# Fused cross-attention and mixture-of-experts layer: sync-queue transfers spread over the frame, probability blocks turned at the end of VectorE's half in three buffers

### What does this kernel compute?

```python
# B, S, D = 128, 64, 128; 16 heads of 64; all arrays fp32
lat = layer_norm(_layernorm(x)); kv_in = concat([layer_norm(ctx), lat], axis=1)   # 64 + 64 keys a batch
q = (lat @ Wq) * 64 ** -0.5;  k = kv_in @ Wk;  v = kv_in @ Wv                      # by heads
alphas = softmax(where(mask == 0, -inf, q @ k.T))       # 64 queries x 128 keys, by batch and head
x = x + (alphas @ v) @ Wo
xt = _layernorm(x)
scores = sigmoid(xt @ gate_w)                           # 8 experts, the best 2 kept and normalised
dense = normalised top-2 scores, zero elsewhere
h = silu(xt @ w1[e]) * (xt @ w3[e]);  routed = sum_e dense[:, e] * (h @ w2[e])
x = x + (silu(xt @ ws1) * (xt @ ws3)) @ ws2 + routed
```

### What was edited?

Three things are done. The transfers other than the blocks' move to other halves: mask from half 0 to 1, residual from 1 to 2, output from 0 to 3, the gates' store from half 5 to halves 5 and 6, their load from half 6 to half 0 of the next frame, and the keys from half 0 to half 7 of the frame before. VectorE turns the block of its own half behind cT_lo, where it turned the block of the half before behind the reciprocal. The turned blocks have three buffers, not two. The sync queue follows: in half e it stores block e and loads block e-1, where it stored e-1 and loaded e-2.

```diff
--- before.py
+++ after.py
@@ -73,7 +73,7 @@
         probs = [sb(f"probs{n}", [P, P // QUAD, PAIRS, QUAD]) for n in range(4)]
         denom = [sb(f"denom{n}", [P, PAIRS]) for n in range(4)]
         rdenom = [sb(f"rdenom{n}", [P, PAIRS]) for n in range(4)]
-        probsT = [sb(f"probsT{n}", [P, PAIRS * P]) for n in range(2)]
+        probsT = [sb(f"probsT{n}", [P, PAIRS * P]) for n in range(3)]
         probsT_dram = [nc.dram_tensor(f"probsT_dram{n}", [P, PAIRS * P], fp32, kind="Internal").ap() for n in range(3)]
         pT = [sb(f"pT{n}", [P, PAIRS * P]) for n in range(3)]
 
@@ -325,7 +325,7 @@
                 n = s % 3
                 sp.wait_ge(probsT_ready, s + 1)
                 after(sp, pT_loaded[n], 64 * (s // 3))
-                sp.dma_start(probsT_dram[n], probsT[s % 2][:, :]).then_inc(probsT_stored[n], 16)
+                sp.dma_start(probsT_dram[n], probsT[n][:, :]).then_inc(probsT_stored[n], 16)
 
             def load_probs(s):
                 n = s % 3
@@ -340,35 +340,36 @@
                 i = 2 * j + p
                 for k in range(HALVES):
                     e = HALVES * i + k
+                    if has_half(e - 0):
+                        store_probs(e - 0)
                     if has_half(e - 1):
-                        store_probs(e - 1)
-                    if has_half(e - 2):
-                        load_probs(e - 2)
-                    if k == 0 and has(j, p, -1, NG - 3):
-                        load_kv(j, p + 2)
+                        load_probs(e - 1)
+                    if k == 0 and has(j, p, 3, NG + 1):
+                        sp.wait_ge(gates_stored, 64 * (i - 2))
+                        after(sp, h_routed_done, NT * (i - 3))
+                        for a in range(2):
+                            sp.dma_start(gates[FH * a:FH * (a + 1), :, :],
+                                         gates_dram.rearrange("(r a) t -> a r t", a=2)[a, :, :].partition_broadcast(FH)
+                                         ).then_inc(gates_loaded, 16)
+                    if k == 1 and has(j, p, -1, NG - 3):
                         load_mask(j, p + 2)
-                    if k == 0 and has(j, p, 4, NG + 2):
-                        store_out(i - 1)
-                    if k == 1 and has(j, p, 0, NG - 1):
+                    if k == 2 and has(j, p, 0, NG - 1):
 
                         after(sp, x1_step, 3 * (i - 2) + 1)
                         sp.dma_start(x_res[p][:, :, :],
                                      x.rearrange("b s d -> (b s) d")[bass.ds(GT * i, GT), :].rearrange("(t q) d -> q t d", q=P)
                                      ).then_inc(x_res_loaded[p], 16)
-                    if k == 5 and has(j, p, 2, NG):
+                    if k == 3 and has(j, p, 4, NG + 2):
+                        store_out(i - 1)
+                    if k in (5, 6) and has(j, p, 2, NG):
 
                         sp.wait_ge(gate_step, GATE_STEPS * (i - 1))
                         after(sp, gates_loaded, 32 * (i - 2))
-                        for a in range(P // QUAD):
+                        for a in (0, 1) if k == 5 else (2, 3):
                             sp.dma_start(gates_dram.rearrange("e (t a q) -> e t a q", t=TT, a=P // QUAD)[:, :, a, :],
                                          g_denseT[QUAD * a:QUAD * a + E, :, :]).then_inc(gates_stored, 16)
-                    if k == 6 and has(j, p, 2, NG):
-                        sp.wait_ge(gates_stored, 64 * (i - 1))
-                        after(sp, h_routed_done, NT * (i - 2))
-                        for a in range(2):
-                            sp.dma_start(gates[FH * a:FH * (a + 1), :, :],
-                                         gates_dram.rearrange("(r a) t -> a r t", a=2)[a, :, :].partition_broadcast(FH)
-                                         ).then_inc(gates_loaded, 16)
+                    if k == 7 and has(j, p, -2, NG - 4):
+                        load_kv(j, p + 3)
                 if i == NG + 2:
                     store_out(i)
 
@@ -678,13 +679,6 @@
                         dve.wait_ge(exp_done, PAIRS * (e + 1))
                         after(dve, probs_ready, e - 3)
                         nc.vector.reciprocal(rdenom[n][:, :], denom[n][:, :]).then_inc(rdenom_ready, 1)
-                    if has_half(e - 1):
-                        c = e - 1
-                        dve.wait_ge(probs_ready, c + 1)
-                        if c >= 2:
-                            dve.wait_ge(probsT_stored[(c - 2) % 3], 16 * ((c - 2) // 3 + 1))
-                        nc.vector.transpose(probsT[c % 2][:, :], probs[c % 4][:, :, :, :].rearrange("p c r k -> p (c r k)")
-                                            ).then_inc(probsT_ready, 1)
                     if k == (7 if i < LAST else 4) and has(j, p, 3, NG + 1):
                         dve.wait_ge(y_in_psum, i - 2)
                         after(dve, out_stored[1 - p], 16 * (j + (p - 3) // 2))
@@ -716,6 +710,12 @@
                         nc.vector.tensor_tensor(cT_lo[g % 2][:, kl % 4, kl // 4, :], C_ps[c % 2][:, :],
                                                 cT_hi[g % 2][:, kl % 4, kl // 4, :].bitcast(fp32),
                                                 ALU.subtract).then_inc(cT_lo_ready, 1)
+                    if has_half(e):
+                        c = e
+                        dve.wait_ge(probs_ready, c + 1)
+                        after(dve, probsT_stored[c % 3], 16 * (c // 3))
+                        nc.vector.transpose(probsT[c % 3][:, :], probs[c % 4][:, :, :, :].rearrange("p c r k -> p (c r k)")
+                                            ).then_inc(probsT_ready, 1)
                     if k in (3, 4) and i < LAST:
                         gate_part({3: 6, 4: 11}[k])
                     if k == x1_half(i) and has(j, p, 1, NG):
```

### Where does the old version spend its time?

The page is one execution under the profiler, slowest core; times in us unless marked ns, Lnnn a source line. Parts: engine busy times, 40 slices in busy tenths (PEclk is TensorE's granted clock), DMA queues, the critical chain, the costliest instruction groups (busy, mean ns, idle before and its releaser), DMA issues.

```text
span 1152.1 us, 28179 instructions
## 1 busy us (share of the span) xinstructions
PE 1083.4 (94%) x7720; PEld 941.8 (82%) x7720; DVE 926.4 (80%) x4095; ACT 792.1 (69%) x2924; POOL 615.2 (53%) x717
## 2 busy tenths in 40 slices
PE   6899999999999999999999999999999999999976
PEld 6788887888888788888888888888888888888755
DVE  3878887888887788888888888778888788888756
ACT  4887777776777677777776677776777776777631
POOL 5555555555555455555555555555555555554421
PEclk9999999999999999999999999999999999999979
DMA  5455455555455555455555555555455555545531
GB/s 153 141 165 155 152 169 161 163 153 154 150 170 155 162 147 159 145 172 161 171 155 154 154 158 170 168 152 149 137 168 168 168 151 154 155 149 163 157 117 33
DMA packets 248717, 176.81 MB, mean 153 GB/s; under 512 B 29424, under 2 KB 215408, under 8 KB 248560
## 3 DMA queue, kind: packets, MB, share of 16 engines
q1 hardware_dynamic: 247376, 173.96, 50.8%
q10 hardware_dynamic: 1184, 1.05, 0.3%
HBM read 103.35 MB, written 71.56 MB: 152 GB/s over the span
## 4 chain that ended last, share of the span: by engine, by line
SPq 26%; PE 24%; DVE 21%; DMA 11%; issue 11%; ACT 5%; POOL 0%; DVEq 0%; POOLq 0%; ACTq 0%
SPq L335 13%; DMA pT<-probsT_dram 9%; SPq L363 6%; PE bank L860 5%; PE bank L873 4%; PE bank L815 4%; PE bank L817 3%; PE bank L816 3%; SPq L328 3%; DVE logits L671 3%; DVE probsT L686 3%; ACT probs L557 3%; SPq L369 3%; DVE h L704 2%; DVE g_eq L603 2%
## 5 line engine op out<-in xcount | busy, mean ns | idle before, releaser
L453 POOL TENSOR_TENSOR probs<-probs,rdenom 128x512 f32<-128x512 f32 x256 | 266.4, 1041 | 405.0 <-DVE rdenom L680 400.4
L557 ACT ACTIVATE probs<-logits,neg_max 128x128 f32<-128x128 f32 x1024 | 398.7, 396 | 0.9 <-DVE neg_max L671 0.9
L873 PEld LDWEIGHTS bank<-kvT,tT 128*128 128x128 f32 x2048 | 268.8, 192 | 120.3 <-issue 106.8
L860 PE MATMUL bank<-pT,kv_f 128*128 128x512 f32 x512 | 269.3, 607 | 44.2 <-DMA pT<-probsT_dram 43.9
L873 PE MATMUL bank<-kvT,tT 128*128 128x128 f32 x2048 | 270.7, 275 | 0.0
L716 DVE TENSOR_TENSOR cT_lo<-bank,cT_hi 128x512 fp32r<-128x512 f32 x256 | 175.2, 685 | 83.8 <-ACT cT_hi L527 83.7
L671 DVE CUSTOM_DVE_ANT_0 logits<-bank,mask_add 128x128 f32<-128x128 f32 x1024 | 232.6, 282 | 6.1 <-PE bank L873 5.9
L527 ACT CAST cT_hi<-bank 128x512 fp32r<-128x512 f32 x256 | 150.0, 586 | 113.1 <-PE bank L860 112.5
L557 ACT ACTIVATION_READ_ACCUMULATOR probs<-logits,neg_max 128x1 f32 x1024 | 197.6, 193 | 0.0
L512 ACT ACTIVATE h_tanh<-bank 128x256 f32<-128x256 f32 x160 | 61.6, 385 | 180.7 <-PE bank L817 178.3
L686 DVE STREAM_TRANSPOSE probsT<-probs 128x512 f32<-128x512 f32 x256 | 176.0, 688 | 0.7 <-issue 0.5
(11 more groups left out here) (102 smaller groups left out, 1996.4 us busy)
## 6 DMA issues: line engine op xcount, KB each, us to landing
probsT_dram<-probsT SPq DMA_DIRECT2D x256, 256.0 KB, 2.4
pT<-probsT_dram SPq DMA_DIRECT2D x1024, 64.0 KB, 2.2
gates<-gates_dram SPq DMA_DIRECT2D x62, 256.0 KB, 4.2
kv_raw<-in_ctx SPq DMA_DIRECT2D x32, 128.0 KB, 2.8
kv_raw<-in_x SPq DMA_DIRECT2D x32, 128.0 KB, 2.9
mask_raw<-in_mask_BxS_ik SPq DMA_DIRECT2D x32, 128.0 KB, 3.4
x_res<-in_x SPq DMA_DIRECT2D x32, 128.0 KB, 2.7
out<-out_sb SPq DMA_DIRECT2D x32, 128.0 KB, 3.0
```

The costliest lines, as they stand in the source:

```text
L453: nc.gpsimd.tensor_tensor(by_pair, by_pair, rdenom[n][:, :].unsqueeze(2).unsqueeze(3).broadcast_to([P, PAIRS, P // QUAD, QUAD]), ALU.mult) ...
L557: nc.scalar.activation(probs[c % 4][:, :, r, :], logits[c % 2][:, r, :].rearrange("p (c k) -> p c k", k=QUAD), ACT.Exp, bias=neg_max[c % 2 ...
L860: nc.tensor.matmul(C_ps[c % 2][:, :], kv_f[g % 3][:, kl % 4, :], pT[c % 3][:, :], start=True, stop=True).then_inc(C_in_psum, 1)
L873: last = nc.tensor.matmul(S_ps[c % 2][:, P * r:P * (r + 1)], tT[:, kl % 4, hd:hd + 2, :], kvT[g % 2][:, kl % 4, :], start=True, stop=True)
```

### How fast was the old version?

| | |
|---|---|
| median of three runs | 1154.0 us (1153.74 to 1157.89) |
| profiled execution, its own time | 1153.85 us |
| its span | 1152.1 us |
| TensorE matmul busy | 1083.4 us (94%) |
| VectorE busy | 926.4 us (80%) |
| ScalarE busy | 792.1 us (69%) |
| GpSimd busy | 615.2 us (53%) |
| granted TensorE clock, mean | 0.989 |
| DMA, mean | 153 GB/s |
| store of a block, 256 KB, issue to landing | 2.4 us |
| load of a quarter of a block, 64 KB | 2.2 us |

### Did it help?

Run time went down by 1.2%.

The changed kernel takes 1140.7 us (median of four, 1139.65 to 1143.92), the kernel before on the same chip 1155.95 us: a ratio of 0.9876, 95% interval 0.9847 to 0.9905. That is 15 us faster, about half of the 30 us that were forecast (1.2% where 2.6% was forecast), and inside the stated range of 1108 to 1146 us.

What follows compares the result with a forecast made beforehand. The prediction took TensorE to bound the kernel, waiting for transposed blocks from DRAM. Its sum was 1154.0 - 43.9 (those waits) + 8 (x2T_lo delayed) + 6 (remaining waits) = 1124 us, range 1108 to 1146 us.

Steps and rivals of the forecast that it cites:

- What bounds the kernel: TensorE bounds the kernel, its one large wait being 43.9 us in 42 waits for transposed blocks from DRAM.
- How the wait arose: On the sync queue, a run of other transfers delays a store and the next load; splitting it removes about 2 us.
- The price on x2T_lo: On VectorE, the 0.70 us transpose between cT_lo and x2T_lo delays x2T_lo some 0.25 us in 31 frames, 8 us.
- way to a slower kernel: VectorE waits for GpSimd, delaying x2T_lo about a microsecond per frame; load waits return: 1162 us; slower by over 0.5%: 0.06.
- The rest of waits: On TensorE, once it runs ahead, other chains and transfers sharing the queues leave waits, allowed at 6 us.
- The gain: On TensorE, the waits for transposed blocks, about 1 us each, nearly all go: 43.9 us off.

### Why was the prediction right about the way and wrong about the size?

**What bounds the kernel: right.** It was said that TensorE bounds the kernel and that its one large wait was for the turned blocks coming back from DRAM. That wait fell from 43.9 to 2.2 us, and the kernel got faster.

**How the wait arose: right, though either part of the change would have done.** It was said that a run of four other transfers on the sync queue held up a store, and the next load behind it, and that the earlier turn would help as well. Each part takes most of the wait by itself: with only the other transfers moved the wait was 15.2 us and the kernel took 1116.98 us; with only the turn moved the wait was 4.6 us and it took 1136.57 us, both against 1156.29 us before.

**The price on x2T_lo: the step that failed.** It was seen that the turn would stand between cT_lo and x2T_lo, and that TensorE had no slack there, but it was put at 0.25 us in 31 frames, 8 us. TensorE's wait for x2T_lo rose from 1.9 to 30.4 us, so the term measured 28.5 us, 0.9 us a frame. This is the main cause of the missing half: with x2T_lo put ahead of the turn, and nothing else changed, the wait is 2.2 us and the kernel takes 1111.94 us, 28.8 us less than the changed kernel's 1140.7 (27.7 less than its 1139.63 when it was measured again). The size was off for two reasons, both seen in one frame of the changed kernel:

- The turn was taken to start when cT_lo ends. It needs the block of its own half, whose reciprocal VectorE had written just before cT_lo; GpSimd took 1.04 us from 629.73 us to multiply it, and VectorE stood 0.49 us. In the kernel before, VectorE turned the block of the half before: the turn that began at 599.30 us there took a block that GpSimd had finished at 597.61 us, the line below, and VectorE never waited for GpSimd ahead of a turn. This wait was named only as the way to a slower kernel, and not put into the sum.

```profile
596.57 1.04 POOL L453 TENSOR_TENSOR probs<-probs,rdenom 128x512 f32<-128x512 f32 x1
```

- The frame that was read gave 0.48 us of the turn's 0.70 us for free, because VectorE stood there for x2T_hi anyway. In the changed kernel x2T_hi was ready at 630.28, as cT_lo ended at 630.31, and VectorE waited for it in 2 frames in place of 26.

```profile
DVE x2T_lo L740 <- ACT x2T_hi L540: 13.0, 26, 1.0
```

```profile
DVE probsT L717 <- POOL probs L454: 45.4, 71, 1.2
...
DVE x2T_lo L740 <- ACT x2T_hi L541: 2.9, 2, 1.8
```

The first line is a wait of VectorE before the change (us in total, times, longest us), the other two are after it.

**The rest of waits: near in size, of another kind.** Six us were allowed for other chains and for transfers that share the queues. The waits for pT that stayed are 2.2 us, but the gates' load, moved to half 0, lands after GpSimd wants it: GpSimd waited 90.2 us instead of 2.6 us. With the gates' store and load put back, and nothing else changed, the kernel took 1131.98 us at a granted clock of 0.995 to 0.996, and the changed kernel's fastest run, at 0.996, took 1135.79 us. With x2T_lo ahead of the turn as well, putting them back took the time from 1111.94 to 1102.85 us. So the late gates cost about 4 us in the one order and 8 to 10 us in the other. The prediction had the gates only as a burden on the other loads, which they were not; that its allowance comes near the cost is luck.

**The gain: too small.** The forecast took 43.9 us off, the wait in the matmul row. With x2T_lo ahead of the turn and the gates put back, so that both prices are gone, the kernel is 53 us faster than the kernel before (1102.85 against 1156.12 us). TensorE's weight loads waited 54.9 us for pT before and 3.2 us after the change, as the last section shows. With these the sum is -51.7 + 28.5 + 4 to 8 us, that is -19 to -15 us, and 15 us were measured (1155.95 to 1140.7). This is a rough account: it takes the gain from the weight-load row and the price from the matmul row, and the changed kernel's own runs differ by 5.6 us with the granted clock (1135.79 us at 0.996, 1141.43 at 0.991). By the weight-load row alone, where the wait ahead of the matmuls that wait for x2T_lo rose from 1.1 to 34.7 us, the sum would be -14 to -10 us. The errors have different signs; had only the price on x2T_lo been mis-sized, the time would have been 1145 us.

**The way to a slower kernel: half of it came true.** The strongest way to the other side was that VectorE would stand at the end of a half for GpSimd, that this would push x2T_lo by about a microsecond in every frame, and that the load waits would come back, 1162 us in all. x2T_lo was indeed pushed by about a microsecond in every frame. But this alone was worth 28 us against 44 to 55 us of waits removed, and the load waits did not come back.

### What carries over to other kernels?

When an operation is moved within an in-order engine's program, list what now stands behind it and who waits for that, and price it with the operation's own input as well: here 0.49 us of waiting for GpSimd came on top of 0.64 us of turning, in the one half in which TensorE needs VectorE's next result at once. Leave the moved operation behind such a result: that one exchange of order was worth 28 us. When two measures are aimed at the same wait, price each alone; here either removed most of it, and the one without a price on VectorE gave 39 us by itself (1116.98 against 1156.29 us).

### What did the runs show of the hardware?

**A wait can hide in the matmul row.** All kernels issue the same 7720 matmuls, but the matmul row was busy for 1083.4 us before, 1080.4 us after and 1068.9 us with both mended (x2T_lo ahead of the turn, and the gates' store and load put back in halves 5 and 6), at a granted clock of 0.989 to 0.992. The weight-load row shows waits that the matmul row draws as longer matmuls. These are weight-load waits before the change, after it, with x2T_lo ahead of the turn and nothing else changed ("x2T_lo first" below), and with both mended, in this order:

```profile
PEld bank L860 <- DMA pT<-probsT_dram: 54.9, 49, 3.4
```

```profile
PEld bank L815 <- DVE h L698: 6.3, 16, 1.4
...
PEld bank L860 <- DMA pT<-probsT_dram: 3.2, 5, 1.4
```

```profile
PEld bank L815 <- DVE h L698: 8.0, 20, 1.4
PEld bank L881 <- POOL x L442: 3.6, 3, 2.9
...
PEld bank L860 <- DMA pT<-probsT_dram: 2.4, 4, 0.8
```

```profile
PEld bank L860 <- DMA pT<-probsT_dram: 6.6, 5, 3.4
...
PEld bank L815 <- DVE h L698: 2.2, 2, 1.4
```

From 60 to 1000 us TensorE was "busy" for 938.5 of 940 us with x2T_lo first and for 940.0 with both mended, yet it did 6784 matmuls in the one and 6838 in the other, 0.8%. The Trainium skill, Perfetto Trace Analysis, Identifying the Most-Contended Engine, says that the matmul row's busy share is no good measure of how close a kernel is to the roofline, since matmuls are pipelined, and points to the weight loads' busy share beside the share of peak throughput. This case's traces agree: in the same stretch the weight loads were busy for 822.95 us in the slower kernel and for 827.73 us in the faster.

**GpSimd at work makes a small VectorE operation longer.** In the frames shown here, the way from the late gates to TensorE leads over this. With x2T_lo first, GpSimd gets the gates late in half 2 and starts the next block's multiplication 0.4 us later than it would; g_gt on VectorE takes 0.87 us:

```profile
621.77 1.04 POOL L454 TENSOR_TENSOR probs<-probs,rdenom 128x512 f32<-128x512 f32 x1
622.09 0.87 DVE L602 TENSOR_TENSOR g_gt<-g_score 128x128 f32<-128x128 f32 x1
...
628.07 0.19 PEld L815 LDWEIGHTS bank<-x2T_hi,w_hi 128*128 128x128 f32 x1 [0.26 <-DVE h L698]
```

With both mended the same operation takes 0.48 us, and the weight load in the half after has no wait:

```profile
615.94 1.04 POOL L454 TENSOR_TENSOR probs<-probs,rdenom 128x512 f32<-128x512 f32 x1 [2.38 <-DVE rdenom L681]
616.65 0.48 DVE L602 TENSOR_TENSOR g_gt<-g_score 128x128 f32<-128x128 f32 x1
...
622.29 0.19 PEld L815 LDWEIGHTS bank<-x2T_hi,w_hi 128*128 128x128 f32 x1
```

In both frames g_gt ends 0.15 us after GpSimd's operation ends (622.96 behind 622.81, 617.13 behind 616.98), although it starts 0.34 us after the operation ahead of it in both. With x2T_lo first it ends 0.14 to 0.16 us behind the end of an operation of GpSimd in 29 of the 32 frames, and takes 0.42 to 1.10 us in them. Where GpSimd did nothing, near the end of the kernel with both mended, it took 0.29 us:

```profile
1072.31 0.29 DVE L602 TENSOR_TENSOR g_gt<-g_score 128x128 f32<-128x128 f32 x1
```

So it is GpSimd's operation that holds it. Over the run VectorE was busy for 921.5 us in the one and 910.1 us in the other, for the same 4095 instructions. The Trainium skill, Advanced Engine Details and Errata, Mode Summary, notes that "The second Vector SBUF port is shared with GPSIMD", and that GpSimd's instructions and VectorE's two-port ones block each other. These frames agree as to the blocking; the trace does not name the mode in which g_gt ran, so that the port is the reason is not shown.

The weight-load waits differ between these two kernels by 5.8 us (8.0 - 2.2) on h and 2.8 us (3.6 - 0.8) on x, and by 4.2 us the other way on pT (2.4 against 6.6), a net 4.4 us of the 9 us between them. From 60 to 1000 us only the waits on h are left of these three, 5.2 us with x2T_lo first and none with both mended, while the 0.8% of the matmuls is worth 7.5 us. The rest is not accounted for.
